# A two-layer decoder in one kernel on one core: another order of the Silu rounds and of the work behind the last context pair

## The chip, the core and the metric

The kernel runs on 1 core of one Trainium2 chip. The time is device microseconds (us) of one execution. Before the change it was 501.37 us, the median of 3 runs (501.33 to 501.39).

## What is computed

The input is 8 sequences of 56 tokens with 256 features each, and a context of 8 x 1500 x 256. Two decoder layers are applied; cut to what matters here:

```
x = x + L0_attn(layernorm(x))                 # causal attention, 16 heads of 128
x = x + L0_xattn(layernorm(x), ctx, mask)     # attention over 1500 context rows, 16 heads of 16
x = x + L0_ffn(layernorm(x))                  # quantised: silu(gate) * up, Hadamard transform, down
x = x + L1_attn(layernorm(x))                 # attention over the batch, for each position of a sequence
x = x + L1_xattn(layernorm(x), ctx)           # y = Z + summary(ctx); layernorm(y) * gamma + beta
x = x + L1_ffn(layernorm(x))                  # h = x @ W1; q = clip(round(10 h)); gelu(q / 10) @ W2
```

In the second layer the "summary" is a decayed sum of the context, projected twice. It is added to the normalised tokens, the sum is normalised again (with gamma and beta), and what comes of it is normalised once more as the input of the last feed-forward layer.

## The kernel before, in words

The 448 tokens lie in 4 tiles of 112 (two sequences each). The kernel has three parts. First comes the first attention, head by head (to about 130 us). Then follow 48 rounds over the context, called pairs (`PAIRS`, from about 142 to 425 us): a unit of 500 context rows is rounded and projected to keys and values, and each of its two pairs is scored, exponentiated, clipped and multiplied into the values. Six rounds go over one sequence, so 12 over one tile. Behind the pairs comes the rest of the last two tiles (425 us to the end), called the tail here.

Nothing is scheduled by a program. Each engine has its instructions written out in order, and waits at semaphores. In round `s` every engine goes through the same list of steps, and for a tile `t` the number `o = s - 12 * (t + 1)` says which step of that tile's second half (context output, feed-forward, second layer) is put into this round. So a tile's steps are spread over the rounds of the next tiles. On ScalarE the functions `first`, `early` and `late` (L582 to L622) hold these steps, on VectorE `early`, `between` and `late` (L1179 to L1221), on TensorE `early` and `late` (L1691 to L1726).

The steps that the change touches:

- `root(k, t)` (L327, ScalarE): Ln and Exp of the variance of normalisation k (5: before the summary, 6: behind it, 7: before the last feed-forward layer). It waits for VectorE's variance (`s_var`). VectorE's `polish(k, t)` (L787) waits for it.
- `add_summary(t)` (L1153), `add_normalised(t)` (L1161) and `normalise7(t)` (L1166), VectorE: the steps around normalisations 5, 6 and 7. The first makes the variance for `root(6, t)`, the second that for `root(7, t)`, the third makes the input `x7n` of the last feed-forward layer.
- `take_k(u, m)` (L1001, VectorE) moves projected keys out of PSUM; TensorE's value projection of the same round waits for it and, in the next round, its scores. `remainder(u)` (L829, VectorE) makes the low part of a context unit for the next round.
- The Silu rounds 16, 28 and 40 (`SILU`): ScalarE loads the Silu table, takes the Silu of one tile's gate values, and loads the table of Ln and Exp back. VectorE takes over a value move and a rounding in these rounds, and the key move (`take_k`) in the rounds behind them (`BEHIND`: 17, 29, 41).
- Step o = 3 of a tile on ScalarE: `move_gB` (L505) and `move_xqT` (L501), two small moves for which TensorE's gate projection (`gate_up(t, 0)`, L1589) waits in the same round. Round 27 holds step 15 of tile 0 and step 3 of tile 1, round 39 those of tiles 1 and 2.
- The first pair of a sequence may only be accumulated once `take_raw` (L986, VectorE) has moved the sum of the sequence before: TensorE's `weighted_values` (L1528) of pairs 18, 30 and 42 wait for that, in rounds 19, 31 and 43.

In the tail ScalarE's list (L652 to L736) changes the function table with `preload_act_table` and `back()`; `gelu(t)` needs the Gelu table, `root` and `softmax_exp` that of Ln and Exp. VectorE's list is L1253 to L1333, TensorE's L1787 to L1895. There `turn_attended` and `project_attended` finish the batch attention, `turn_x7`, `hidden(t, half)` and `hidden_part(t, half)` are the last feed-forward layer of tiles 0 to 2 (up and down), and the last tile goes through it in quarters (L1884 to L1895). `keep_warm(n)` (L1728) runs n matmuls whose result nobody reads.

Of the kernel before, what the change touches and what calls it, by code (L numbers as in the profile page):

```python
# [7 lines left out]
ACT = mybir.ActivationFunctionType  # L8
# [40 lines left out]
def decoder(nc, x, ctx_t, mask, wqk, wvp, wo, hbias, mats, qkv1, proj1, gate, up, down, w1, w2, rows, single, cols,  # L49
            scal, consts, out):  # L50
    with ExitStack() as ctx:
# [272 lines left out]
        def _(act):  # L324
# [257 lines left out]
            def first(t, o):  # L582
                if o == 2:
                    root(2, t)
                if o == 8:
                    move_y2(t)
                if o == 14:
                    root(5, t)

            def early(t, o):  # L590
                if o == 1:
                    move_ctxT(t)
                if o == 3:
                    move_gB(t)
                    move_xqT(t)
                if o == 10:
                    move_tw(t)
                if o == 11:
                    move_xbe(t)
                if o == 16:  # L600
                    root(6, t)
                if o == 18:
                    move_x7T(t)

            def late(t, o):
# [13 lines left out]
                if o == 12:  # L619
                    move_aT(t)  # L620
                if o == 16:
                    root(7, t)  # L622

# [56 lines left out]
            for half in range(2):  # L680
# [7 lines left out]
            move_tw(3)  # L688
            root(5, 2)
            act.wait_ge(s_qkv, 5)  # L690
            nc.scalar.activation(kv1[:, :, 6:8, :].rearrange("p k b e -> p b k e"),
                                 pvb[0:TT, 0:D].rearrange("p (b k e) -> p b k e", b=2, k=2), ACT.Copy).then_inc(s_kve, 1)
            root(6, 2)
            move_xbe(3)
            act.wait_ge(s_zl, 2)
            nc.scalar.activation(hz[1], hz[1], ACT.Relu, bias=low[:, 1:2], scale=-1.0).then_inc(s_zh, 1)
            act.wait_ge(s_zh, 1)
            nc.scalar.activation(hz[1], hz[1], ACT.Identity, bias=low[:, 2:3], scale=-1.0).then_inc(s_z1, 1)
            act.wait_ge(s_var[6], 3)
            move_sy(3)  # L700
            nc.scalar.preload_act_table(ACT.Gelu_apprx_tanh)
            gelu(0)
            gelu(1)
            back()
            softmax_exp(3)
            root(7, 2)
            move_x7T(2)
            move_h(2, 0)
            move_h(2, 1)
            move_aT(3)  # L710
            root(5, 3)
            nc.scalar.preload_act_table(ACT.Gelu_apprx_tanh)
            gelu(2)
            back()
            root(6, 3)
            root(7, 3)
            nc.scalar.preload_act_table(ACT.Gelu_apprx_tanh)
            move_x7T(3)

            def move_quarter(k):  # L720
# [19 lines left out]
        def _(dve):  # L740
# [438 lines left out]
            def early(t, o):  # L1179
# [13 lines left out]
                if o == 12:  # L1193
                    weights(t)
                    attend(t)
                    gather(t)
                if o == 16:
                    add_summary(t)
                if o == 17:
                    normalise7(t)  # L1200

            def between(t, o):
                if o == 2:
                    add_delta(t)
                if o == 8:
                    quantise_hidden(t)

            def late(t, o):
# [9 lines left out]
                if o == 13:  # L1218
                    add_proj(t)
                if o == 16:  # L1220
                    add_normalised(t)  # L1221

            for s in range(PAIRS - 2):
                if s % 2 and s // 2 + 2 < B * UPB:
                    remainder(s // 2 + 2)
                if s in BEHIND:
                    take_k(s // 2 + 1, 1)
                if s in (1, 3, 5):
# [78 lines left out]
            add_proj(2)  # L1307
            add_summary(2)
            dve.wait_ge(s_qkv, 4)
# [4 lines left out]
            below(3)  # L1314
            add_normalised(2)
            weights(3)
            normalise7(2)
            attend(3)
            gather(3)
            clip_hidden(2, 0)  # L1320
            clip_hidden(2, 1)
            last_add(0)
            add_proj(3)
            add_summary(3)
            add_normalised(3)
            last_add(1)
            normalise7(3)
            last_add(2)
            for k in range(4):
                dve.wait_ge(s_z, 7 + k)  # L1330
                link(nc.vector.tensor_scalar(quarter[k], quarter[k], MAGIC + 32767.0, MAGIC - 32768.0, ALU.min, ALU.max))
                nc.vector.tensor_scalar(quarter[k], quarter[k], -MAGIC, 0.1, ALU.add, ALU.mult).then_inc(s_hq, 1)
            last_add(3)  # L1333


        @block.tensor
        def _(pe):
# [522 lines left out]
            last.then_inc(s_sy, 1)  # L1860
            keep_warm(12)
            pe.wait_ge(s_kve, 7)
            hidden_part(0, 0)
            hidden_part(0, 1)
            keep_warm(3)
            turn_x7(2)
            keep_warm(1)
            hidden(2, 0)
            hidden(2, 1)
            keep_warm(4)  # L1870
            turn_attended(3)
            keep_warm(1)
            project_attended(3)
            keep_warm(1)
            pe.wait_ge(s_z, 6)
            hidden_part(1, 0)
            hidden_part(1, 1)
            hidden_part(2, 0)
            hidden_part(2, 1)
            keep_warm(4)  # L1880
            turn_x7(3)
            keep_warm(1)
            pe.wait_ge(s_x7e, 4)
            for f in range(FC):  # L1884
# [3 lines left out]
                if f % 2:  # L1888
                    last.then_inc(s_h, 1)
            for f in range(FC):  # L1890
                if f % 2 == 0:
# [81 lines left out]
```

## Time and profile before

| | |
|---|---|
| median of 3 runs | 501.37 us |
| the profiled execution | 500.37 us |
| its span, first to last instruction | 498.6 us |
| TensorE (PE) busy | 475.3 us, 95% of the span |
| weight loads (PEld) | 406.9 us, 82% |
| VectorE (DVE) busy | 365.3 us, 73% |
| ScalarE (ACT) busy | 321.6 us, 65% |
| mean granted TensorE clock | 0.992 of full speed |
| chain that ended last | PE 69%, DVE 20%, ACT 5%, issue 4%, DMA 1% |

A share of busy time says little about one stage. What a step is worth is read in its stretch: which wait ends last there, and who is idle. In the rows below, PE is TensorE, DVE VectorE, ACT ScalarE; L12 is line 12 of the kernel before.

### The profile page before, as it was taken

The page shows a single profiled execution, that of the slowest core. Times are in us where ns is not written, and L with a number is a line of the kernel's source. Part 1 is how long each engine was busy: PE and PEld are TensorE (multiplying, and loading weights), DVE is VectorE, ACT ScalarE, POOL GpSimd, SP SyncE. Part 2 cuts the span into 40 slices and gives each one's busy share as a digit, 9 for nine tenths or more (in the row PEclk, how much of TensorE's full clock was granted, in tenths as well). Part 3 has the DMA queues.
Part 4 walks back from the last instruction along what each step waited for, and adds up shares of the span by engine and source line. Part 5 has one row for each costly group of instructions (what it writes and reads, how often), then busy time and mean ns, then how long its engine had stood idle before and what let it go on. Part 6 is the DMA issues. An engine that isn't in the chain of part 4 may idle for free.

```text
span 498.6 us, 16397 instructions
## 1 busy us (share of the span) xinstructions
PE 475.3 (95%) x7061; PEld 406.9 (82%) x7067; DVE 365.3 (73%) x820; ACT 321.6 (65%) x591; POOL 4.2 (1%) x15
## 2 busy tenths in 40 slices
PE   7999999999989999999999999899999999896897
PEld 7999999999878888878888888788888788684575
DVE  5576887887658755567966579966969975798973
ACT  4677787877566666677566566666667556445644
POOL 1000000000000000000000000000000000000000
PEclk9999999999999999999999999999999999988999
DMA  6376452200501211111111111111111100000000
GB/s 201 108 254 203 168 166 84 64 23 28 206 1 45 79 50 44 44 44 44 44 44 44 44 44 44 44 44 44 42 44 44 44 3 3 3 1 0 1 11 28
DMA packets 12236, 30.86 MB, mean 62 GB/s; under 512 B 1666, under 2 KB 4867, under 8 KB 11396
## 3 DMA queue, kind: packets, MB, share of 16 engines
q1 hardware_dynamic: 11716, 29.08, 18.2%
q8 instruction: 56, 0.92, 0.7%
q0 software_dynamic: 192, 0.51, 0.3%
q10 hardware_dynamic: 256, 0.23, 0.1%
q14 instruction: 16, 0.13, 0.1%
HBM read 29.35 MB, written 0.46 MB: 60 GB/s over the span
## 4 chain that ended last, share of the span: by engine, by line
PE 69%; DVE 20%; ACT 5%; issue 4%; DMA 1%; DVEq 0%; ACTq 0%
PE psb L1461 10%; PE psb L1451 9%; PE psa L1370 8%; PE psa L1522 8%; PE psb L1540 6%; PE psa L1383 4%; PE pst L1392 4%; PE psb L1423 3%; PE psa L1403 2%; ACT shared L628 2%; DVE shared L998 1%; DVE st L782 1%; PE pst L1607 1%; DVE scratch L972 1%; PE psb L1414 1%
## 5 line engine op out<-in xcount | busy, mean ns | idle before, releaser
L1461 PE MATMUL psb<-wkv,cx 128*125 128x256 f32 x576 | 80.3, 288 | 2.7 <-DVE kx L1004 2.7
L1451 PE MATMUL psb<-cx,wkv 128*128 128x500 f32 x276 | 74.5, 405 | 0.8 <-ACT vmem L471 0.8
L1461 PEld LDWEIGHTS psb<-wkv,cx 128*125 128x125 f32 x576 | 71.0, 186 | 4.9 <-DVE kx L1004 3.0
L471 ACT ACTIVATE vmem<-psb 125x512 f32<-125x512 f32 x45 | 26.8, 596 | 50.1 <-PE psb L1461 49.8
L1451 PEld LDWEIGHTS psb<-cx,wkv 128*128 128x128 f32 x276 | 48.3, 188 | 12.6 <-ACT vmem L471 1.1
L1522 PE MATMUL psa<-qb,kx 32*125 32x112 f32 x1536 | 54.7, 279 | 0.8 <-ACT shared L628 0.6
L998 DVE TENSOR_SCALAR shared<-shared,top 125x896 f32<-125x896 f32 x48 | 30.8, 683 | 32.8 <-ACT shared L628 32.6
L1522 PEld LDWEIGHTS psa<-qb,kx 32*125 32x125 f32 x1536 | 46.3, 183 | 8.3 <-issue 3.5
L628 ACT ACTIVATE shared<-psa 125x1792 f32<-125x1792 f32 x24 | 40.0, 1668 | 17.4 <-PE psa L1522 17.2
L1370 PE MATMUL psa<-cx 128*128 128x448 f32 x192 | 44.5, 382 | 0.7 <-ACT cx L362 0.7
L628 ACT ACTIVATE smem<-psa 125x1792 f32<-125x1792 f32 x23 | 38.3, 1667 | 9.4 <-PE psa L1522 9.4
L998 DVE TENSOR_SCALAR smem<-smem,top 125x896 f32<-125x896 f32 x48 | 30.8, 681 | 16.5 <-ACT smem L628 16.0
L1370 PEld LDWEIGHTS psa<-cx 128*128 128x128 f32 x192 | 36.1, 195 | 3.8 <-DVE cx L797 1.0
L972 DVE CUSTOM_DVE_ANT_0 scratch<-ring,cw 128x500 f32<-128x500 f32 x48 | 32.3, 672 | 0.1
L377 ACT ACTIVATE shared<-shared,negmax 112x112 f32<-112x112 f32 x64 | 24.1, 377 | 10.0 <-DVE negmax L872 10.0
L832 DVE TENSOR_TENSOR cx<-ring,cx 128x1000 fp32r<-128x1000 f32 x24 | 28.7, 1194 | 2.5 <-ACT cx L393 2.0
L464 ACT ACTIVATE kx<-psb,cols_sb 128x500 f32<-128x500 f32 x43 | 28.8, 671 | 2.4 <-PE psb L1451 2.2
L1540 PEld LDWEIGHTS psb<-shared,vmem 125*32 125x32 f32 x1536 | 20.4, 110 | 8.5 <-issue 6.9
L1540 PEld LDWEIGHTS psb<-smem,vmem 125*32 125x32 f32 x1536 | 20.3, 110 | 8.0 <-issue 7.7
L1383 PE MATMUL psa<-wkv,cx 128*112 128x256 f32 x192 | 25.2, 280 | 0.0
L1383 PEld LDWEIGHTS psa<-wkv,cx 128*112 128x112 f32 x192 | 24.4, 174 | 0.7
L1540 PE MATMUL psb<-shared,vmem 125*32 125x56 f32 x1536 | 24.1, 214 | 0.3 <-DVE craw L989 0.3
(350 smaller groups left out, 833.7 us busy)
## 6 DMA issues: line engine op xcount, KB each, us to landing
ring<-ctx_t_dram SPq DMA_DIRECT2D x24, 500.0 KB, 3.4
whd<-wqk_dram SPq DMA_DIRECT2D x16, 256.0 KB, 2.7
qb<-wvp_dram SPq DMA_DIRECT2D x8, 256.0 KB, 2.8
whd<-wo_dram SPq DMA_DIRECT2D x16, 128.0 KB, 2.6
wraw<-w_dram SPq DMA_DIRECT2D x2, 1024.0 KB, 5.8
mats_sb<-mats_dram SPq DMA_DIRECT2D x1, 1536.0 KB, 8.1
wraw<-gate_dram SPq DMA_DIRECT2D x1, 1024.0 KB, 6.8
wraw<-up_dram SPq DMA_DIRECT2D x1, 1024.0 KB, 6.5
```

The source lines that it names most:

```text
L464: nc.scalar.activation(kx[u % 2][:, m, :], bank[:, 0:UT], ACT.Identity, bias=cols_sb[:, 1, m:m + 1]).then_inc(s_ke, 1)
L471: nc.scalar.activation(vu[u % 2][:, 2 * r:2 * r + 2, :, 0:XD], bank[0:CT, :].rearrange("p (t h d) -> p t h d", t=2, d=XD), ACT.Copy).then_ ...
L628: nc.scalar.activation(ex[s % 2], psa[0:CT, :, 0:448], ACT.Exp, scale=0.25).then_inc(s_ex, 1)
L832: nc.vector.tensor_tensor(cx[LO][u % 2][:, :, :], ctxs[u % 3], cx[HI][u % 2][:, :, :].bitcast(F32), ALU.subtract).then_inc(s_cx, 1)
L972: nc.vector.tensor_tensor_reduce(out=wscr[:, c, :], in0=ctxs[u % 3][:, c, :], in1=cw[:, (u % UPB) * UT:(u % UPB + 1) * UT], scale=1.0, sca ...
L998: nc.vector.tensor_scalar(half, half, top[:, pp // 2 // UPB, key:key + 1], 1.0 / ECLIP, ALU.min, ALU.max).then_inc(s_clip, 1)
L1370: last = nc.tensor.matmul(PS[0][:, part, 0:TOK], cq[a][h % 2][:, (c * 2 + part) * P:(c * 2 + part + 1) * P], x0[b][:, c, :], start=(a == b ...
L1383: last = nc.tensor.matmul(A2[0:TT, i * D:(i + 1) * D], x0[b][:, c, t * TT:(t + 1) * TT], wkv[a][:, j % 2, c, :], start=(a == b and c == 0) ...
L1451: last = nc.tensor.matmul(bank[:, 0:UT], wkv[a][:, 0, c, m * P:(m + 1) * P], cx[b][u % 2][:, c, :], start=(a == b and c == 0), stop=(a == ...
L1461: last = nc.tensor.matmul(bank[0:CT, t * D:(t + 1) * D], cx[b][u % 2][:, c, a0:a0 + CT], wkv[a][:, 1, c, :], start=(a == b and c == 0), st ...
L1522: last = nc.tensor.matmul(psa[0:CT, g, t * 224 + c * 112:t * 224 + (c + 1) * 112], kx[u % 2][32 * g:32 * g + 32, c, a0:a0 + CT], qb[32 * g ...
L1540: last = nc.tensor.matmul(pvb[32 * i:32 * i + 32, q * S:(q + 1) * S], vu[u % 2][:, 2 * r + t, 4 * q + i, :], ex[pp % 2][:, g, a0:a0 + S], ...
```

## The change

It has three parts. (1) For tiles 0 and 1 the steps around normalisations 6 and 7 move: on VectorE `add_summary` goes from step 16 to step 15, `add_normalised` from the end of step 16 to the end of step 15, and `normalise7` in step 17 from ahead of the clip of the pair to behind it; on ScalarE `root(6)` goes from step 16 (just ahead of the Silu table) to the front of step 15, `root(7)` from the end of step 16 to the front of step 17. (2) In rounds 17, 29 and 41 VectorE runs `take_k` ahead of `remainder` instead of behind it. (3) In the tail the batch attention of tile 3 goes ahead of the summary, the two normalisations and the last layer of tile 2; two changes of the function table fall away; TensorE's down projection of tile 2 (`hidden_part(2)`) goes behind the last tile's up projection; the numbers of `keep_warm` change.

```diff
@@ ScalarE, first / early / late
+                if o == 15:
+                    root(6, t)
+                if o == 17:
+                    root(7, t)
...
-                if o == 16:
-                    root(6, t)
...
-                if o == 16:
-                    root(7, t)
@@ ScalarE, tail
             root(5, 2)
+            act.wait_ge(s_zl, 2)
+            nc.scalar.activation(hz[1], hz[1], ACT.Relu, bias=low[:, 1:2], scale=-1.0).then_inc(s_zh, 1)
             act.wait_ge(s_qkv, 5)
             nc.scalar.activation(kv1[:, :, 6:8, :].rearrange("p k b e -> p b k e"),
                                  pvb[0:TT, 0:D].rearrange("p (b k e) -> p b k e", b=2, k=2), ACT.Copy).then_inc(s_kve, 1)
-            root(6, 2)
+            nc.scalar.preload_act_table(ACT.Gelu_apprx_tanh)
+            gelu(0)
             move_xbe(3)
-            act.wait_ge(s_zl, 2)
-            nc.scalar.activation(hz[1], hz[1], ACT.Relu, bias=low[:, 1:2], scale=-1.0).then_inc(s_zh, 1)
...
-            act.wait_ge(s_var[6], 3)
-            move_sy(3)
-            nc.scalar.preload_act_table(ACT.Gelu_apprx_tanh)
-            gelu(0)
             gelu(1)
             back()
             softmax_exp(3)
+            root(6, 2)
+            move_sy(3)
+            move_aT(3)
             root(7, 2)
             move_x7T(2)
+            root(5, 3)
             move_h(2, 0)
+            root(6, 3)
             move_h(2, 1)
-            move_aT(3)
-            root(5, 3)
-            nc.scalar.preload_act_table(ACT.Gelu_apprx_tanh)
-            gelu(2)
-            back()
-            root(6, 3)
             root(7, 3)
             nc.scalar.preload_act_table(ACT.Gelu_apprx_tanh)
             move_x7T(3)
+            gelu(2)
@@ VectorE, early / between / late
-                if o == 16:
+                if o == 15:
                     add_summary(t)
-                if o == 17:
-                    normalise7(t)
...
+                if o == 17:
+                    normalise7(t)
...
-                if o == 16:
+                if o == 15:
                     add_normalised(t)
@@ VectorE, the rounds
+                if s in BEHIND:
+                    take_k(s // 2 + 1, 1)
                 if s % 2 and s // 2 + 2 < B * UPB:
                     remainder(s // 2 + 2)
-                if s in BEHIND:
-                    take_k(s // 2 + 1, 1)
@@ VectorE, tail
             add_proj(2)
-            add_summary(2)
             dve.wait_ge(s_qkv, 4)
             spread(3, 0, 6, T1[0:TT, 0:D])
...
             below(3)
-            add_normalised(2)
+            add_summary(2)
             weights(3)
-            normalise7(2)
             attend(3)
             gather(3)
-            clip_hidden(2, 0)
-            clip_hidden(2, 1)
+            add_normalised(2)
+            normalise7(2)
             last_add(0)
             add_proj(3)
             add_summary(3)
+            clip_hidden(2, 0)
             add_normalised(3)
+            clip_hidden(2, 1)
+            normalise7(3)
             last_add(1)
-            normalise7(3)
-            last_add(2)
...
+            last_add(2)
             last_add(3)
```

ScalarE in round 27 (and 39, with the other tile). The two rows of `root(6)` (out `lnv` and `y`) are new; `gB` and `xqT` are the moves for which the gate projection of the next tile waits.

```order
 L628 ACTIVATE smem<-psa 125x1792 [waits s_pv,s_qk]
 L464 ACTIVATE kx<-psb,cols_sb 128x500 [waits s_qk,s_kp]
+L333 ACTIVATE lnv<-mv,eps 112x1 [waits s_var6]
+L337 ACTIVATE y<-lnv 112x1 [waits s_act]
 L507 ACTIVATE gB<-pst 128x112 [waits s_gb]
 L503 ACTIVATE xqT<-pst 128x224 [waits s_xqt]
```

The Ln and the Exp of normalisation 6 now stand ahead of the two moves, and wait for VectorE's variance (`s_var6`).

VectorE from the end of round 28 into round 29 before the change. Out `cx` from `ring,cx` is `remainder`, `kx` is `take_k`, the rows from L790 to L785 are `add_normalised`, L1168 ends `normalise7`.

```order
L827 CAST cx<-ring 128x1000 [waits s_kp,s_cx,s_vp,s_ctx1]
L790 SCALAR_TENSOR_TENSOR yt<-y,nx 112x1 [waits s_rs6]
L792 SCALAR_TENSOR_TENSOR rs<-yt,y 112x1 [waits s_dve]
L1163 SCALAR_TENSOR_TENSOR xs<-wraw,rs,xs 112x256 [waits s_dve]
L782 BN_STATS st<-xs 112x6 [waits s_dve]
L783 BN_AGGR mv<-st 112x2 [waits s_dve]
L785 TENSOR_SCALAR nx<-mv 112x1 [waits s_var7]
L832 TENSOR_TENSOR cx<-ring,cx 128x1000 [waits s_ch,s_dve]
L1004 TENSOR_SCALAR kx<-psb,cols_sb 128x500 [waits s_qk,s_kp]
L790 SCALAR_TENSOR_TENSOR yt<-y,nx 112x1 [waits s_rs7]
L792 SCALAR_TENSOR_TENSOR rs<-yt,y 112x1 [waits s_dve]
L1168 TENSOR_SCALAR wraw<-xs,mv,rs 112x256 [waits s_dve]
```

The same place in the changed kernel (its lines are three lower):

```order
L824 CAST cx<-ring 128x1000 [waits s_kp,s_cx,s_vp,s_ctx1]
L1001 TENSOR_SCALAR kx<-psb,cols_sb 128x500 [waits s_qk,s_kp]
L829 TENSOR_TENSOR cx<-ring,cx 128x1000 [waits s_ch]
L995 TENSOR_SCALAR smem<-smem,top 125x4x224 [waits s_ex]
L995 TENSOR_SCALAR smem<-smem,top 125x4x224
L787 SCALAR_TENSOR_TENSOR yt<-y,nx 112x1 [waits s_rs7]
L789 SCALAR_TENSOR_TENSOR rs<-yt,y 112x1 [waits s_dve]
L1165 TENSOR_SCALAR wraw<-xs,mv,rs 112x256 [waits s_dve]
```

`take_k` now follows the cast of the round before directly, and `remainder`, the clip (out `smem`) and `normalise7` stand behind it.

TensorE near the end of the program before the change. L1782 is `hidden_part` (here that of tile 2), L1675 `turn_x7(3)`, L1886 the up projection of the last tile in quarters.

```order
L1782 MATMUL psa<-wraw,qb 112x256 [waits s_hg]
L1782 MATMUL psa<-wraw,qb 112x256 x3
L1782 MATMUL psa<-wraw,qb 112x256 [waits s_hg]
L1782 MATMUL psa<-wraw,qb 112x256 x3
L1731 MATMUL psb<-wter,identb 128x512 x4
L1675 MATMUL pst<-cst,wraw 128x112 [waits s_x7n]
L1675 MATMUL pst<-cst,wraw 128x112
L1731 MATMUL psb<-wter,identb 128x512
L1886 MATMUL psa<-xnT,wraw 128x112 [waits s_x7e]
L1886 MATMUL psa<-xnT,wraw 128x112 x7
L1886 MATMUL pst<-xnT,wraw 128x112 x4
L1886 MATMUL psb<-xnT,wraw 128x112 x4
```

The same in the changed kernel (L1672 is `turn_x7(3)`, L1879 the up projection, L1779 `hidden_part(2)`, L1888 the down projection of the last tile):

```order
L1672 MATMUL pst<-cst,wraw 128x112 [waits s_x7n]
L1672 MATMUL pst<-cst,wraw 128x112
L1728 MATMUL psb<-wter,identb 128x512
L1879 MATMUL psa<-xnT,wraw 128x112 [waits s_x7e]
L1879 MATMUL psa<-xnT,wraw 128x112 x7
L1879 MATMUL pst<-xnT,wraw 128x112 x4
L1879 MATMUL psb<-xnT,wraw 128x112 x4
L1779 MATMUL psa<-wraw,qb 112x256 [waits s_hg]
L1779 MATMUL psa<-wraw,qb 112x256 x3
L1779 MATMUL psa<-wraw,qb 112x256 [waits s_hg]
L1779 MATMUL psa<-wraw,qb 112x256 x3
L1888 MATMUL pst<-wraw,kx 112x256 [waits s_hg]
```

`hidden_part(2)` went from ahead of `turn_x7(3)` to between the last tile's up and down projections.

## Rows read from the trace of the kernel before

**Rows 1.** Who waited for whom, TensorE in the pairs, 140 to 430 us

```profile
PE psb L1461 <- DVE kx L1004: 2.7, 2, 1.5
```

**Rows 2.** Timeline of ScalarE, rounds 27 and 28: start, us, instruction, idle time before it

```profile
300.60 0.26 ACT L507 ACTIVATE gB<-pst 128x112 f32<-128x112 f32 x1 [0.62 <-PE pst L1580]
301.16 0.36 ACT L503 ACTIVATE xqT<-pst 128x224 bf16<-128x224 bf16 x1 [0.30 <-PE pst L1573]
...
306.66 0.30 ACT L333 ACTIVATE lnv<-mv,eps 112x1 f32<-112x1 f32 x1
306.99 0.20 ACT L337 ACTIVATE y<-lnv 112x1 f32<-112x1 f32 x1
```

**Rows 3.** Timeline of VectorE, rounds 27 to 30

```profile
301.82 1.27 DVE L998 TENSOR_SCALAR smem<-smem,top 125x896 f32<-125x896 f32 x2
...
304.61 0.21 DVE L790 SCALAR_TENSOR_TENSOR yt<-y,nx 112x1 f32<-112x1 f32 x1
...
306.03 0.18 DVE L783 BATCH_NORM_AGGREGATE mv<-st 112x2 f32<-112x6 f32 x1
...
312.48 1.20 DVE L832 TENSOR_TENSOR cx<-ring,cx 128x1000 fp32r<-128x1000 f32 x1 [0.28 <-DVE nx L785]
...
323.83 0.38 DVE L989 COPY craw<-psb 128x224 f32<-128x224 f32 x1
```

**Rows 4.** Timeline of TensorE, rounds 27 to 31

```profile
302.45 0.96 PE L1585 MATMUL pst<-xqT,wter 128*128 128x112 bf16 x16
...
310.35 1.62 PE L1451 MATMUL psb<-cx,wkv 128*128 128x500 f32 x6
...
314.38 1.69 PE L1461 MATMUL psb<-wkv,cx 128*125 128x256 f32 x12 [1.49 <-DVE kx L1004]
...
324.26 0.99 PE L1540 MATMUL psb<-shared,vmem 125*32 125x56 f32 x64 [0.26 <-DVE craw L989]
```

**Rows 5.** Timeline of VectorE, rounds 17 and 18

```profile
237.22 0.74 DVE L1004 TENSOR_SCALAR kx<-psb,cols_sb 128x500 f32<-128x500 f32 x1 [0.91 <-PE psb L1451]
...
246.68 0.39 DVE L989 COPY craw<-psb 128x224 f32<-128x224 f32 x1
```

**Rows 6.** Timeline of TensorE, round 19

```profile
247.43 0.99 PE L1540 MATMUL psb<-shared,vmem 125*32 125x56 f32 x64
```

**Rows 7.** Timeline of VectorE, tail

```profile
459.05 0.22 DVE L790 SCALAR_TENSOR_TENSOR yt<-y,nx 112x1 f32<-112x1 f32 x1 [0.31 <-ACT y L337]
...
471.20 2.28 DVE L1131 TENSOR_TENSOR wraw<-p,kv 112x2048 f32<-112x2048 f32 x1
...
475.85 0.39 DVE L1172 TENSOR_SCALAR qb<-qb 128x448 f32<-128x448 f32 x1
```

**Rows 8.** Timeline of TensorE, tail

```profile
451.44 0.37 PE L1768 MATMUL pst<-identb,mats_sb 112*128 112x112 bf16 x4 [2.65 <-DVE mats_sb L1298]
...
458.59 1.12 PE L1840 MATMUL pst<-qkv_sb,x4T 128*112 128x256 f32 x4 [0.73 <-ACT tw L530]
...
472.21 3.83 PE L1687 MATMUL psa<-xnT,wraw 128*128 128x112 f32 x32 [0.23 <-ACT xnT L562]
...
482.67 3.71 PE L1782 MATMUL psa<-wraw,qb 128*112 128x256 f32 x16 [0.35 <-ACT qb L580]
...
488.54 2.04 PE L1886 MATMUL psa<-xnT,wraw 128*128 128x112 f32 x16 [0.23 <-ACT xnT L562]
...
492.20 3.62 PE L1893 MATMUL pst<-wraw,kx 128*112 128x256 f32 x16
```

**Rows 9.** Timeline of ScalarE, tail

```profile
476.07 0.63 ACT L566 ACTIVATE qb<-psa,magic 128x448 f32<-128x448 f32 x1 [1.15 <-PE psa L1687]
...
480.37 1.28 ACT L712 ACT_TABLE_LOAD   x1
```

**Rows 10.** Engines by stretch: us, busy PE, PEld, DVE, ACT, POOL, PEclk, DMA share, GB/s

```profile
313.00:316.00 3.00, 1.62 (x12) 1.48 (x12) 2.93 (x7) 1.13 (x1) 0.00 (x0) 1.00 0.03 8
452.00:458.00 6.00, 5.30 (x24) 3.14 (x25) 4.68 (x14) 3.57 (x9) 0.00 (x0) 0.72 0.00 0
```

More of the change, by code:

```diff
@@ L1860, in _ @@
             last.then_inc(s_sy, 1)
-            keep_warm(12)
+            keep_warm(2)
             pe.wait_ge(s_kve, 7)
@@ L1864, in _ @@
             hidden_part(0, 1)
-            keep_warm(3)
+            keep_warm(8)
+            turn_attended(3)
+            keep_warm(1)
+            project_attended(3)
+            keep_warm(6)
             turn_x7(2)
@@ L1869, in _ @@
             hidden(2, 1)
[L1870 to L1874, printed above, removed]
             pe.wait_ge(s_z, 6)
@@ L1877, in _ @@
             hidden_part(1, 1)
-            hidden_part(2, 0)
-            hidden_part(2, 1)
-            keep_warm(4)
             turn_x7(3)
@@ L1889, in _ @@
                     last.then_inc(s_h, 1)
+            hidden_part(2, 0)
+            hidden_part(2, 1)
             for f in range(FC):
```

## The prediction

> **What bounds the kernel.** Three views were read, in this order. First the page's strips: TensorE is busy in nearly every slice up to the end of the pairs, so in that stretch a change of order can bring only what TensorE waits. Second, who waited for whom in the pairs: the largest entry is TensorE waiting for `take_k`, two waits, 2.7 us together, the longer one 1.5 us [rows 1]. It stands in round 29, ahead of the value projection [rows 4]. All else that TensorE waits in the pairs comes in pieces of 0.5 us or less. Third, the timelines of the three engines around that wait. There the reader should see that TensorE's wait is not the whole bound: VectorE works without a break from the clip in round 27 to `take_raw` in round 30 (its only idle row in between is 0.28 us, ahead of `remainder`) [rows 3], and TensorE again waits for it, 0.26 us, before pair 30 [rows 4]. A TensorE that gets through round 29 sooner meets `take_raw` at the same time, as long as VectorE has the same list to do. In the tail the chain alternates between engines; there the instructions are followed one by one. A measurement of this kernel can tell about 0.2%, 1.0 us, from no change.
>
> **Part 1, step 15 instead of 16 (rounds 27 and 39).** Nothing is added on any engine; the same instructions stand elsewhere, and no DMA is issued by the moved steps. What is new is a wait: ScalarE's `root(6)` for the variance that `add_summary` makes in the same round. VectorE comes to `add_summary` when `remainder` is done, at 301.82, where the clip starts now; its variance comes 1.60 us into it (304.61 to the end of the aggregate at 306.21), so at 303.42 [rows 3]. Ln and Exp take 0.53 us together, so ScalarE is free at 304.0 [rows 2]. Behind them are queued `gB` (0.26) and `xqT` (0.36), which before began at 300.60 and 301.16, as soon as TensorE had their inputs [rows 2]. They now end at 304.6, and the gate projection, which waits for both and began at 302.45 [rows 4], begins at 304.65: **2.2 us** later on TensorE. Behind TensorE's stalled gate projection is queued everything else of its list, scores of pair 28 first; ScalarE's exponentials wait for these, so all engines move.
>
> Could the stall be worth nothing? Only if TensorE were waiting later anyway. It was, 1.5 us in round 29, and that is what part 2 removes; so the two are taken together.
>
> **Part 2, `take_k` ahead of `remainder`.** In round 29 `take_k` needs TensorE's key projection, which ended at 310.35 + 1.62 = 311.97 [rows 4] and now ends 2.2 us later, at 314.2. VectorE waits there with `remainder`, the clip and all behind it queued. Before, it began this piece of its list (`remainder` first, which needs nothing of TensorE) at 312.48 and reached `take_raw` at 323.83 [rows 3]. From `take_k` to `take_raw` the instructions are the same in another order, 11.35 us. They now begin at 314.2, 1.7 us later; `take_raw` and with it pair 30 on TensorE (324.26) come **1.7 us** late. TensorE's wait of 1.5 us for `take_k` is gone: it reaches pair 30 only 0.7 us late and waits the other 1.0 us there.
>
> Rounds 39 to 43 repeat this with tiles 1 and 2. The removed wait is 2.7 - 1.5 = 1.2 us there [rows 1], 0.3 less to set against the stall, so **2.0 us**.
>
> Round 17 has part 2 alone, since tile 0 has no tile ahead of it. `take_k` waited 0.91 us for TensorE there, until 237.22, with `remainder` done in the meantime [rows 5]. Now `remainder` stands behind it: 1.1 us (the 1.20 of its row less the overlap with its neighbour) later for all that follows up to `take_raw`, which ended at 247.07 [rows 5]. Pair 18 started at 247.43 [rows 6], so 0.4 us of it is covered by slack and **0.7 us** is left. Bounds: 0, if the slack is a little longer, and 1.1.
>
> **Part 3, the tail.** VectorE's list from `add_summary(2)` to the end of `gather(3)` took 459.05 to 475.85, 16.80 us without a break [rows 7]. `normalise7(2)`, which feeds the last feed-forward layer of tile 2, came ahead of `attend(3)`, at 471.20 [rows 7]. Now it is the last of the same instructions. The list begins with the products of the batch attention, as soon as the queries are projected, at 458.59 + 1.12 = 459.7 [rows 8], so it ends at 476.5; and between `add_normalised(2)` and `normalise7(2)` the weights no longer stand, so VectorE waits for `root(7, 2)`, Ln and Exp of 0.5 us [rows 2]. That gives 477.0, **5.8 us later** than 471.20.
>
> TensorE's chain from there to the end: `hidden(2)` starts 1.0 us behind that point, as before (472.21) [rows 8], at 478.0; 3.83 us of it to 481.85; the move of its last half on ScalarE, 0.63 and a wait of some hundredths [rows 9], to 482.5; `hidden_part(1)`, 3.71 [rows 8], to 486.2. There `turn_x7(3)` can follow at once if VectorE has the last tile ready by then. VectorE takes `add_proj(3)` directly behind `normalise7(2)` and `last_add(0)`, at some 477.3, and from there its list is as before but for the two clips of tile 2, which stand where it waited for ScalarE's table visit; so I take the tile as ready, and nothing as left over of the two loads of 1.28 us that fall away [rows 9]. In no case can the turn come before 486.2. Turn and move take some 0.9 us (a little less than the 1.0 above), to 487.1, where before the up projection began at 488.54 [rows 8]: 1.4 us won. But behind it now stands `hidden_part(2)`. Up projection 3.7 (488.54 to 492.20), `hidden_part(2)` 3.7, down projection 3.6 [rows 8]: 498.1, against 492.20 + 3.62 = 495.8 before. **2.3 us** later. Bounds: were there no waits at all on TensorE from 478.0 on, the five blocks (3.83, 3.71, 3.7, 3.7, 3.6) alone would end at 496.5, so at least 0.7 us late; above, the clock (below).
>
> **The sum.** 0.7 + 1.7 + 2.0 + 2.3 = 6.7 us. The profiled execution took 500.37, so 507.1; the median of the runs shown is 1.0 us above it, so 501.37 + 6.7 = **508.1 us**.
>
> **Clock, weighed.** Half clock is 1.2 instead of 2.4 GHz. After a TensorE wait of 2.65 us (before 451.44) [rows 8] the granted clock over 452 to 458 was 0.72, which is 0.28 x 6 = 1.7 us of full-clock work lost; around the 1.5 us wait it stayed at 1.00 [rows 10]. The new waits of 2.2 us, in rounds 27 and 39, lie between; a third, ahead of `turn_attended(3)` in the tail, is of like size. So each costs nothing or about 1.7 us. I take nothing for the sum, since the 1.5 us wait is the nearest in place (it stands in the same rounds) and not far in size.
> The Trainium skill ("TensorE: Matmul & The Clock Gate", part 1) says that the throttled clock is the default and recent activity releases it, which speaks against a change that opens new idle stretches; by that rule alone all three would be followed by half clock, and the sum would be 5.1 us more, 513.2. The rows agree for the wait of 2.65 us and not for that of 1.5.
>
> **Rivals.**
> - *The clock falls* behind one or more of the new waits: 1.7 us each, 509.8 to 513.2. For: the row of 2.65 us. Against: that of 1.5 us. Chance 0.30.
> - *A smaller loss*: ScalarE's stall is partly covered, or TensorE's tail closes up; round 17 costs nothing (-0.7) and the tail only its lower bound (-1.6): 505.8, and with half the stall in the pairs 504. Chance 0.12.
> - *Faster: the two waits of TensorE in the pairs and the two table loads go, and nothing takes their place.* 2.7 us [rows 1] and 2.6 us [rows 9]: 496.1. This decides itself at one point, ScalarE's row of `gB`: `root(6)` would have to be through by 300.60, 3.4 us earlier than worked out; ScalarE is idle only 0.62 us ahead of that row [rows 2]. And in the tail `hidden_part(2)` would have to find TensorE idle. Chance 0.05.
> - *Nothing moves*: gains and losses cancel, or the reordered list is waited for elsewhere anyway, 501.4. Chance 0.04.
>
> **How the numbers follow.** The forecast, 506.5 to 509.5, has the remaining 0.49. Low 505.0 leaves out the two last rivals and part of the smaller loss; high 511.8 takes in one fall of the clock and two, not three: some 0.17 is left out. Faster by over 0.2%: 0.05. Within 0.2%: 0.04. Slower: 0.91.
>
> **What would show it.** ScalarE's timeline in round 27: Ln of normalisation 6 directly behind the key move, ending some 3.5 us behind it, with idle time released by VectorE's variance. TensorE: idle of about 2 us before the gate projections of rounds 27 and 39, released by `xqT`; none for `take_k`; about 1 us before pairs 30 and 42. VectorE: idle of about 2 us before `take_k` in rounds 17, 29 and 41. In the tail: `hidden(2)` 5.8 us later against the tail's start, `hidden_part(2)` running between two dense blocks up to the end. The prediction is wrong if the gate projection of round 27 starts on time, or if pair 30 comes no later than before against pair 26, or if the up projection of the last tile starts over 3.6 us earlier against the end of the pairs.

## The result, and the profile of the changed kernel

The changed kernel took 508.04 us (median of 4 runs, 507.12 to 509.15), the kernel before 501.35 us on the same chip: 1.0137 times the time, interval 1.0115 to 1.0158, so 6.7 us slower. 508.1 had been forecast. A second series gave 1.0161 (1.0140 to 1.0182). Its profiled execution spans 506.5 us, against 498.6. VectorE's and TensorE's lines in the changed kernel are three to seven lower than before, ScalarE's in the pairs the same.

Who waited for whom, TensorE of the changed kernel in the pairs (us in total, times, longest), answers to [rows 1]:

```profile
PE pst L1582 <- ACT xqT L503: 3.7, 2, 1.8
PE psb L1448 <- ACT vmem L471: 2.6, 3, 1.6
PE psb L1537 <- DVE craw L986: 1.1, 2, 0.7
```

The waits for `take_k`, 2.7 us, are gone. In their place stand 3.7 us ahead of the gate projections, 2.6 us ahead of the key projection (0.8 before; `vmem` L471 is ScalarE's value move) and 1.1 us for `take_raw` (0.3 before). ScalarE of the changed kernel in round 27, to be read beside [rows 2]:

```profile
305.11 0.29 ACT L333 ACTIVATE lnv<-mv,eps 112x1 f32<-112x1 f32 x1 [3.49 <-DVE mv L780]
305.44 0.20 ACT L337 ACTIVATE y<-lnv 112x1 f32<-112x1 f32 x1
305.54 0.24 ACT L507 ACTIVATE gB<-pst 128x112 f32<-128x112 f32 x1
305.69 0.35 ACT L503 ACTIVATE xqT<-pst 128x224 bf16<-128x224 bf16 x1
```

ScalarE stands idle for 3.49 us, waiting for VectorE's variance, with the two moves queued behind. VectorE in round 29 ([rows 3]), then TensorE in rounds 27 to 31 ([rows 4]) and round 43:

```profile
315.66 0.74 DVE L1001 TENSOR_SCALAR kx<-psb,cols_sb 128x500 f32<-128x500 f32 x1 [1.68 <-PE psb L1448]
```

```profile
306.09 0.96 PE L1582 MATMUL pst<-xqT,wter 128*128 128x112 bf16 x16 [1.85 <-ACT xqT L503]
...
316.47 1.70 PE L1458 MATMUL psb<-wkv,cx 128*125 128x256 f32 x12
...
327.45 0.99 PE L1537 MATMUL psb<-shared,vmem 125*32 125x56 f32 x64 [0.38 <-DVE craw L986]
...
404.59 1.63 PE L1448 MATMUL psb<-cx,wkv 128*128 128x500 f32 x6 [1.57 <-ACT vmem L471]
```

The value projection (316.47) no longer waits for `take_k`; now VectorE waits 1.68 us for TensorE there, and pair 30 (327.45) is late all the same. TensorE in the tail, [rows 8]:

```profile
478.52 0.41 PE L1658 MATMUL pst<-cst,xn 112*128 112x112 f32 x2 [1.58 <-DVE xn L1141]
...
479.38 2.00 PE L1664 MATMUL pst<-proj_sb,xnT 128*112 128x256 f32 x4 [0.23 <-ACT xnT L558]
481.17 2.31 PE L1728 MATMUL psb<-wter,identb 128*128 128x512 bf16 x6
...
484.12 3.83 PE L1684 MATMUL psa<-xnT,wraw 128*128 128x112 f32 x32 [0.23 <-ACT xnT L562]
...
496.68 3.62 PE L1779 MATMUL psa<-wraw,qb 128*112 128x256 f32 x16
500.13 3.62 PE L1888 MATMUL pst<-wraw,kx 128*112 128x256 f32 x16
```

`hidden(2)` starts at 484.12, and `hidden_part(2)` (496.68) runs between the last tile's two projections. Two rows read otherwise than expected: `project_attended` (L1664) took 2.00 us, and the six matmuls of `keep_warm` 2.31. In the kernel before, `project_attended` of the same tile took 1.12 us:

```profile
477.54 1.12 PE L1667 MATMUL pst<-proj_sb,xnT 128*112 128x256 f32 x4 [0.23 <-ACT xnT L558]
```

Engines by stretch of the changed kernel, columns as in [rows 10]; the granted clock is 0.64:

```profile
480.00:484.00 4.00, 3.89 (x13) 1.68 (x11) 2.72 (x10) 0.79 (x4) 0.00 (x0) 0.64 0.10 29
```

Laid against the kernel before instruction by instruction, TensorE is 0.8 us late already at round 16, 1.6 from pair 18 on, 3.2 at pair 30, 5.1 at pair 42, and the last down projection 7.9 us late. The code is the same up to round 16, so the order of the steps does not explain the first 0.8 us; what does is not shown (last section).

### The profile page after: what moved, and what is told of

Same layout as the page of the kernel before. It is cut to its first block, busy times and chain, and to the rows that moved or that the text cites. A ratio compares the mean times of both kernels' runs of the same rounds, so it can differ in the third digit from the quotient of the medians.

```text
span 506.5 us, 16375 instructions
## 1 busy us (share of the span) xinstructions
PE 476.0 (94%) x7053; PEld 407.5 (80%) x7059; DVE 365.5 (72%) x820; ACT 318.0 (63%) x589; POOL 4.2 (1%) x15
## 4 chain that ended last, share of the span: by engine, by line
PE 72%; DVE 19%; ACT 5%; issue 3%; DMA 1%; SPq 0%; DVEq 0%; ACTq 0%
PE psb L1448 10%; PE psb L1458 10%; PE psa L1519 8%; PE psa L1367 8%; PE psb L1537 6%; PE psa L1380 4%; PE pst L1389 3%; PE psb L1420 3%; PE psa L1400 2%; ACT shared L628 2%; PE psa L1779 1%; DVE shared L995 1%; PE pst L1582 1%; PE pst L1604 1%; PE psb L1411 1%
## 5 line engine op out<-in xcount | busy, mean ns | idle before, releaser
L471 ACT ACTIVATE vmem<-psb 125x512 f32<-125x512 f32 x45 | 26.8, 596 | 48.5 <-PE psb L1458 48.2
L393 ACT ACTIVATE cx<-ring 128x1000 fp32r<-128x1000 f32 x21 | 21.8, 1038 | 6.9 <-DMA ring<-ctx_t_dram 6.9
```

Of the source, the lines that this page charges most:

```text
L471: nc.scalar.activation(vu[u % 2][:, 2 * r:2 * r + 2, :, 0:XD], bank[0:CT, :].rearrange("p (t h d) -> p t h d", t=2, d=XD), ACT.Copy).then_ ...
```

## The experiments

Each was timed in five rounds beside the kernel before; ratios are to that. 1 us is 0.0020, and differences in us are taken from the ratios; those of the medians differ from them by up to 0.5. A forecast is compared by what it lies above or below the kernel before.

**Part 1 alone** (the steps of normalisations 6 and 7).

```diff
@@ ScalarE
-  early o == 16: root(6, t);  late o == 16: root(7, t)
+  first o == 15: root(6, t);  first o == 17: root(7, t)
@@ VectorE
-  early o == 16: add_summary(t);  late o == 16: add_normalised(t);  early o == 17: normalise7(t)
+  early o == 15: add_summary(t);  late o == 15: add_normalised(t);  between o == 17: normalise7(t)
```

> The kernel before with part 1 alone (the steps around normalisations 6 and 7 moved, in rounds 27 to 29 and 39 to 41); key move and tail as before. Theory (the stall of ScalarE's root(6) costs only what VectorE's list does not already cost): the gate projections of rounds 27 and 39 wait some 1.9 us, as in the changed kernel, but VectorE's remainder fills most of that time in rounds 29 and 41, so that pairs 30 and 42 come 0.5 to 0.9 us late each: some 502.8 us, 502.2 to 503.4. Rival A (each wait of TensorE counts in full): about 1.9 us twice, 505.1. Rival B (the stall is wholly covered): 501.4.

Measured: 502.98 us, 1.0045 (1.0028 to 1.0063), 2.2 us. The gate projections waited 3.7 us together, and pairs 30 and 42 came 2.0 and 1.4 us later against the rounds ahead of them, more than I had expected. In round 27 part of it was the clock, which fell behind the wait (0.57 over 305 to 309):

```profile
305.01 1.52 PE L1585 MATMUL pst<-xqT,wter 128*128 128x112 bf16 x16 [1.84 <-ACT xqT L503]
306.46 2.03 PE L1522 MATMUL psa<-qb,kx 32*125 32x112 f32 x32
```

These took 0.96 and 1.14 us elsewhere in the same run. Between the theory and rival A, then: `remainder` filled some of the stall, not most.

**Part 2 alone.**

```diff
+                if s in BEHIND:
+                    take_k(s // 2 + 1, 1)
                 if s % 2 and s // 2 + 2 < B * UPB:
                     remainder(s // 2 + 2)
-                if s in BEHIND:
-                    take_k(s // 2 + 1, 1)
```

> The kernel before with part 2 alone (take_k ahead of remainder in rounds 17, 29 and 41). Theory (VectorE's list up to take_raw is the bound in these rounds): the waits of TensorE for take_k in rounds 29 and 41, 2.7 us together, go, but TensorE waits as much ahead of pairs 30 and 42, so nothing is won there; round 17 costs 0.8 us, as read in the changed kernel: some 502.1 us, 501.6 to 502.5. Rival A (the waits for take_k were worth what they show): 2.7 us less and 0.8 more, 499.4. Rival B (round 17 costs nothing either): 501.4 or a little less.

Measured: 500.98 us, 1.0004 (0.9996 to 1.0013), 0.2 us, the lower edge of the theory's span (0.2 to 1.1). The waits for `take_k` went almost wholly, TensorE gained 1.06 us up to pair 29, and all of it was lost ahead of pair 30, in 0.84 us of wait for the value move and 0.33 for `take_raw`. Round 17 cost 0.8 us in the profile. So of those 2.7 us of waiting, the largest entry of the view, some 0.6 were worth anything (0.8 less the 0.2 measured; 0.2 to 1.0 by the interval).

**Parts 1 and 2 together, the tail as before** (the two diffs above).

> The kernel before with parts 1 and 2 together and the tail as before. Alone, part 1 cost 2.2 us and part 2 0.2. Theory (the two meet: with take_k ahead of remainder, VectorE waits idle for the late key projection, which in part 1 alone remainder fills): more than the sum, 3.7 to 4.4 us above the kernel before. Rival (the parts add up): 2.0 to 2.8 above; the rest of the changed kernel's loss would then lie in the tail.

Measured: 503.74 us, 1.0057 (1.0041 to 1.0074), 2.9 us: just above the rival's span, below the theory's, so no meeting of the parts is shown. The pairs cost 2.9 us, not the 4.4 of the forecast.

**Part 3 alone** (all of the change behind the pairs, its core here).

```diff
@@ VectorE
-            add_summary(2)
...
-            add_normalised(2)
+            add_summary(2)
             weights(3)
-            normalise7(2)
             attend(3)
             gather(3)
...
+            add_normalised(2)
+            normalise7(2)
```

> The kernel before with part 3 alone (the order of the tail). Theory (normalise7(2) behind the batch attention starts the last layer of tile 2 later): 2.3 to 2.9 us more than before, 503.6 to 504.3; on TensorE hidden(2) starts 6 to 7 us later than before and hidden_part(2) runs between the last tile's two projections. Rival A (the loss of the changed kernel lies in the pairs, and the tail only shows what came late from them): 501.4 to 502. Rival B (the granted clock behind the wait for the attended sums makes the difference): over 504.5 in runs in which it falls at both waits.

Measured: 503.33 us, 1.0060 (1.0041 to 1.0079), 3.0 us, just above the theory's span. TensorE of this kernel in the tail; the block of queries, to which the tail is tied, started 0.44 us later than before:

```profile
478.51 3.83 PE L1684 MATMUL psa<-xnT,wraw 128*128 128x112 f32 x32 [0.23 <-ACT xnT L562]
...
487.49 2.04 PE L1879 MATMUL psa<-xnT,wraw 128*128 128x112 f32 x16 [0.45 <-ACT xnT L562]
...
494.61 3.62 PE L1888 MATMUL pst<-wraw,kx 128*112 128x256 f32 x16
```

Less the 0.44, `hidden(2)` starts 5.9 us later than in [rows 8], the up projection 1.5 us earlier, the last block 2.0 us later: the tail's chain as it was forecast (5.8, 1.4, 2.3). The clock fell here too, behind the wait of 2.07 us ahead of L1854 (0.51 over 464 to 468), but at no cost to the end: from the block of queries to `turn_attended(3)` it is 15.6 us, as in the changed kernel, and TensorE does not wait there, where it waited 1.58 us in the changed kernel. No run undoes the moves of the tail one by one.

This run also showed a thing of the pairs, which are the same code here as before. TensorE came 0.94 us later behind pair 42. ScalarE's cast of a context unit, which waits for its load, in the kernel before and in this one, and the wait of TensorE that follows:

```profile
397.70 1.04 ACT L393 ACTIVATE cx<-ring 128x1000 fp32r<-128x1000 f32 x1 [1.71 <-DMA ring<-ctx_t_dram]
```

```profile
399.52 1.62 PE L1451 MATMUL psb<-cx,wkv 128*128 128x500 f32 x6 [0.52 <-ACT vmem L471]
```

```profile
398.85 1.04 ACT L393 ACTIVATE cx<-ring 128x1000 fp32r<-128x1000 f32 x1 [2.64 <-DMA ring<-ctx_t_dram]
```

```profile
400.67 1.63 PE L1448 MATMUL psb<-cx,wkv 128*128 128x500 f32 x6 [1.46 <-ACT vmem L471]
```

The load was issued at 393.49 and at 393.70, so it took 4.2 and 5.2 us up to the cast. The kernel whose wait of 2.65 us is filled (below), again with the pairs unchanged, was 0.74 us late at the same place. The profiled run of before had an early load.

**The changed kernel with `root(6)` behind the two moves.**

```diff
@@ ScalarE, first
-                if o == 15:
-                    root(6, t)
@@ ScalarE, early, behind move_gB and move_xqT
+                if o == 15:
+                    root(6, t)
```

> The changed kernel with one thing undone: ScalarE's root(6) of step 15 stands behind move_gB and move_xqT instead of ahead of them; VectorE's order stays as changed. Theory (ScalarE's wait for the variance holds back the two moves, and with them TensorE): the gate projections of rounds 27 and 39 wait for nothing new, pairs 30 and 42 come as in the kernel before or within 0.3 us of it, so 3.4 us of the loss go: some 504.6 us, 504.0 to 505.2. Rival A (VectorE's order, add_summary ahead of the clip, is what makes the pairs late): 507 to 508. Rival B (the wait only moves to the value move behind root(6)): 506 to 507.

Measured: 506.11 us, 1.0116 (1.0098 to 1.0135). The theory's 504.6 is missed: this is 5.8 us above the kernel before, in the span of rival A (5.6 to 6.6), which blames VectorE's order. The first gate projection is on time, but a second wait was hidden behind the first. VectorE in round 28, of the kernel before and of this one, then ScalarE and TensorE of this one:

```profile
303.61 1.08 DVE L1051 TENSOR_TENSOR whd<-pst,gB 128x896 f32<-128x896 f32 x1
```

```profile
309.67 1.09 DVE L1048 TENSOR_TENSOR whd<-pst,gB 128x896 f32<-128x896 f32 x1
```

```profile
310.79 0.95 ACT L512 ACTIVATE whd<-whd 128x896 f32<-128x896 f32 x1 [1.21 <-DVE whd L1048]
```

```profile
310.81 0.96 PE L1582 MATMUL pst<-xqT,wter 128*128 128x112 bf16 x16 [0.71 <-DVE whd L1048]
```

`scale_gate` (L1051 before, L1048 here) comes 6.1 us later, 4.7 of it beyond the 1.4 by which this run was late in round 26, because `add_summary` and `add_normalised` stand ahead of it on VectorE. The Silu and the second gate projection wait for it, and pairs 30 and 42 come 1.0 us late instead of 1.6 and 1.9.

**The same, with `add_normalised` back at step 16, behind `scale_gate`.**

```diff
@@ VectorE, late
-                if o == 15:
+                if o == 16:
                     add_normalised(t)
```

> The variant of the changed kernel whose root(6) stands behind the two moves, and with add_normalised back at the end of step 16, behind scale_gate, on VectorE; add_summary stays at step 15. Theory (what was left of the loss in the pairs there came from add_normalised ahead of scale_gate: the gate projection of round 28 waited 0.71 us for it, and the key projection 0.36 us for the value move): both waits go, take_k waits about 1.1 us less in rounds 29 and 41, pairs 30 and 42 come on time: 2 us less than that variant, 3.0 to 3.9 us above the kernel before. Rival (the bound is the number of instructions on VectorE, so pairs 30 and 42 stay where they were): as that variant, 5.3 to 5.8 above.

Measured: 504.82 us, 1.0088 (1.0069 to 1.0108), 1.4 us less than the variant above and just over the forecast span. Both waits are gone, `scale_gate` stands 1.8 us earlier against round 26, pair 30 comes within 0.15 us of its place, and pair 42 0.45 late. So ScalarE's wait and VectorE's order made the loss in rounds 27 to 31 between them.

**Fill the wait of 1.58 us in the tail** (the changed kernel).

```diff
             hidden_part(0, 1)
-            keep_warm(8)
+            keep_warm(14)
             turn_attended(3)
```

> The changed kernel with 14 instead of 8 matmuls of keep_warm ahead of turn_attended(3) in the tail, where TensorE waited 1.58 us and the granted clock was 0.64 over the 4 us behind it; each such matmul took 0.21 us, so 6 more take 1.3 us of the wait. Theory (the clock fell because of that wait, and it set the end: project_attended took 2.00 us instead of 1.12 and keep_warm(6) 2.31): the clock stays up there, and hidden(2) comes 1.2 to 1.7 us earlier against the block of queries, so 5.2 to 5.8 us above the kernel before instead of 6.7, with a smaller spread. Rival A (the fall stems from the wait of 2.07 us ahead of it, not from this one): as the changed kernel, 6.7 above. Rival B (the matmuls come too late and push the turn): more than 6.7 above.

Measured: 507.63 us, 1.0125 (1.0105 to 1.0146), 6.3 us: between the theory's span and rival A, and it can't be told from the first series of the changed kernel. So both were run once more on one chip.

> The changed kernel once more, for a time on the same chip as the next one: 6.7 us above the kernel before, 5.8 to 7.9. Its tail either shows the granted clock down behind the wait for the attended sums, with project_attended at 2.0 us, or not, at 1.1; with it the run is some 1.7 us longer.

> The changed kernel with 14 instead of 8 matmuls ahead of turn_attended(3), once more, beside the changed kernel itself. Theory (the wait of 1.58 us lets the clock fall in most runs): 1 to 1.7 us less than the changed kernel. Rival (it fell in the one profiled run, and in few others): within 0.6 us of it.

Measured: the changed kernel 509.16 us, 1.0161 (1.0140 to 1.0182); filled 507.09 us, 1.0129 (1.0109 to 1.0149): 1.6 us less, the intervals overlapping by 0.0009. So the times alone do not settle it. The granted clock of these two runs over the 4 us behind the turn, first of the changed kernel, then filled:

```profile
478.00:482.00 4.00, 3.77 (x11) 1.94 (x12) 3.28 (x11) 0.85 (x3) 0.00 (x0) 0.60 0.00 0
```

```profile
478.00:482.00 4.00, 3.45 (x16) 1.72 (x16) 3.24 (x13) 1.21 (x4) 0.00 (x0) 1.00 0.00 0
```

From `turn_attended(3)` to `hidden(2)` it is 5.60 us in both profiles of the changed kernel and 3.91 in both of the filled one: in the profiles this clock fall is on the path and costs 1.7 us. The wait of 2.07 us ahead of it, rival A's, is there in all four.

**The kernel before with its wait of 2.65 us filled.**

```diff
             hidden(1, 1)
-            keep_warm(2)
+            keep_warm(12)
             for half in range(2):
                 turn_xq23(half)
```

> The kernel before with 12 instead of 2 matmuls of keep_warm ahead of the wait of 2.65 us in the tail (10 more, 2.1 us). Theory (that wait is what lets the clock fall to 0.72 over 452 to 458, at a price of up to 1.7 us, of which the profile of the changed kernel, where it did not fall, gave back 0.6): 0.5 to 1.5 us faster. Rival (the clock's loss there is hidden by other engines, or it falls all the same): no change within 0.3 us.

Measured: 500.74 us, 0.9990 (0.9979 to 1.0001): 0.5 us less, between 1.1 and nothing, so at the lower edge of the theory at best. The clock stayed at 1.00 over 450 to 460 in its profile.

**The steps moved later instead of earlier.** With these, `turn_x7` waits for the next tile's quantised hidden values, and the next tile's `project_qkv` for `move_x7T`, since they share a PSUM bank.

```diff
@@ the kernel before
-  o == 16: root(6, t), add_summary(t), add_normalised(t), root(7, t);  o == 17: normalise7(t);  o == 18: turn_x7(t), move_x7T(t)
+  o == 19: add_summary(t);  o == 20: root(6, t), add_normalised(t);  o == 21: root(7, t), normalise7(t), turn_x7(t), move_x7T(t)
```

> The kernel before with the steps around normalisations 6 and 7 of tiles 0 and 1 moved the other way: add_summary to the end of step 19, root(6) and add_normalised to step 20, root(7), normalise7, turn_x7 and move_x7T to step 21 (rounds 31 to 33 and 43 to 45); nothing else changed. Theory (VectorE's list between rounds 27 and 30 is what makes TensorE wait there, so taking 5.3 us of work out of it must pay what putting it earlier did not): TensorE's waits for take_k and take_raw, 2.7 and 0.5 us, go for the most part, and the moved steps find VectorE idle in rounds 32 and 33 (3 us in each): 2 to 3 us faster than the kernel before. Rival A (the wait is only passed on, to the load of the context ring or to the moved steps' new place): no change, within 0.5 us. Rival B (ScalarE's roots stall the exponentials in the new rounds): 1 to 2 us slower.

Measured: 497.35 us, 0.9920 (0.9904 to 0.9935): 4.0 us faster than before (3.2 to 4.8), more than the 2 to 3 forecast, and so faster than both kernels. VectorE and TensorE in rounds 29 to 31 of this kernel:

```profile
313.23 0.74 DVE L1004 TENSOR_SCALAR kx<-psb,cols_sb 128x500 f32<-128x500 f32 x1 [0.91 <-PE psb L1451]
```

```profile
314.04 1.69 PE L1461 MATMUL psb<-wkv,cx 128*125 128x256 f32 x12
...
323.44 0.99 PE L1540 MATMUL psb<-shared,vmem 125*32 125x56 f32 x64
```

TensorE waits neither for `take_k` nor for `take_raw`; each of rounds 27 to 31 and 39 to 43 wins 2.0 us in the profile, and the moved steps give back 0.4 us each behind them.

**The same, with its wait in the tail filled.**

```diff
             hidden(1, 1)
-            keep_warm(2)
+            keep_warm(10)
```

> The kernel with the steps moved later (4.0 us faster than the kernel before) with 10 instead of 2 matmuls of keep_warm ahead of the wait of 2.00 us in the tail (8 more, 1.7 us). Theory (the clock falls behind that wait, as its profile shows, where the turns and the down projection of the last tile took 1.22 and 1.91 us instead of 0.74 and 1.22): 0.3 to 1.2 us faster than without, so 4.3 to 5.2 us below the kernel before. Rival (as in the kernel before, where filling the wait brought 0.2 to 0.5 us): no difference that can be told, 3.5 to 4.5 below.

Measured: 496.90 us, 0.9924 (0.9909 to 0.9939): no difference that can be told.

## Why the prediction was right, point by point

The total, 6.7 us, was right in part by luck: two terms were off and made each other good.

- **Part 1's stall.** Right in place and size. The wait ahead of the gate projections is 1.85 us and they come 2.0 us late (2.2 forecast); Ln follows the key move and waits for VectorE's variance. What the step did not name is the second mechanism on VectorE, `scale_gate` behind `add_summary` and `add_normalised`. It was hidden behind the stall, so the sum did not need it, but undoing the stall alone showed it.
- **Part 2's trade, rounds 27 to 31.** Right: the wait for `take_k` goes, VectorE waits 1.7 us for the key projection, and pair 30 is 1.55 us late against 1.7. TensorE does not wait where it was said to: of the 1.0 us forecast ahead of pair 30, only 0.38 stands there, and 0.83 ahead of the key projection of round 31, whose value move comes behind ScalarE's cast of a context unit, and so behind that unit's load. Both hang on VectorE's list, for the load is issued when VectorE's `weigh` (L972 before) is done: from that issue to pair 30 it is 7.4 us in the twelve profiles that leave the steps in rounds 27 to 30, in whatever order.
- **Round 17.** 0.8 us against 0.7, in every profile with part 2.
- **Rounds 39 to 43, +2.0: mis-sized.** "0.3 less to set against the stall" took `take_raw` for what ends the wait before pair 42. What ended it was the load of a context unit, already before the change: the row at 399.52 above, 0.52 us, lay in the stretch and was passed over. VectorE's list itself came late much as forecast, 1.8 us more than at pair 30 (the load was issued at 398.51 instead of 393.49), but the kernel before was held up there by the load's own time. In the profiles the term reads 1.85, but the load of the profiled run of before came 0.7 to 0.9 us earlier than in two later runs of the same pairs. Timed, both parts together cost 2.9 us (2.1 to 3.7) where the three terms came to 4.4, which leaves some 0.6 for this one.
- **The tail, +2.3.** Right by steps: with part 3 alone, where no clock fall is on the path, `hidden(2)` comes 5.9 us later, the end 2.0.
- **The clock, taken as 0: wrong in the tail.** The third wait, there 1.58 us, let the clock fall, at the price the rival had, 1.7 us. The Trainium skill ("TensorE: Matmul & The Clock Gate", part 1) has the throttled clock as the default, released by recent activity; the trace fits that behind the third wait (0.64 over 480 to 484), while rounds 27 and 39 of the changed kernel stayed at 1.00, so that all three would be followed by half clock was more than came.

By the profiles: 0.8 start, 0.8, 1.55, 1.85 and 2.9 for the tail (about 1.9 of order and 1.7 of clock, less 0.7 because the clock did not fall behind the wait ahead of L1765, as it had before [rows 8, 10]) make the 7.9 us between the spans. Timed, the pairs (2.9) and the tail (3.0) alone make 5.9 us, against 6.7 and 8.1 in the two series of the changed kernel; the clock fall behind the wait of 1.58 us, which only the whole has on its path, is of the size of the rest.

## What to carry to other kernels

The largest wait in the view was worth little by itself, because VectorE's list up to the next meeting point was full: take work out of that list, into rounds where the engine idles, rather than reorder it. A small activation that waits for another engine must not stand ahead of moves that TensorE needs. When a meeting point comes later, look at every wait in the stretch, short ones too, and at how a load's time varies between runs.

## What was not expected of the hardware

**The clock does not follow the length of the wait.** Behind 1.84 us in round 27 (part 1 alone) it was 0.57 over 305 to 309, behind 1.85 us at the same place in the changed kernel 1.00 over 306 to 310. In the tail it was 0.72 behind 2.65 us before [rows 10], 1.00 over 455 to 459 behind 2.56 (parts 1 and 2), and 0.57 over 449 to 453 behind 2.00 (the steps moved later). Over all profiles, it fell within 4 us behind one of the twelve waits of 1.84 or 1.85 us ahead of gate projections, and behind ten of the fourteen waits of 1.2 us ahead of `spread_scale(3)` in the tail (L1580 before). What decides it was not found.

**The first 25 us differ between profiled runs of the same code.** All fourteen profiled runs have the same instructions up to round 16. There the ten profiles of kernels with moved steps, earlier or later, are 0.4 to 1.4 us behind that of the kernel before, and the other three (parts 2 and 3 alone, the kernel before with its wait filled) within 0.2. Much of it is seen in the first projection. Its 12 matmuls in the kernel before, the next head's 12 there, and the first 12 in the changed kernel:

```profile
10.00 4.11 PE L1370 MATMUL psa<-cx 128*128 128x448 f32 x12 [0.72 <-ACT cx L362]
...
16.05 2.68 PE L1370 MATMUL psa<-cx 128*128 128x448 f32 x12
```

```profile
9.80 4.82 PE L1367 MATMUL psa<-cx 128*128 128x448 f32 x12 [0.73 <-ACT cx L362]
```

The granted clock as the profile gives it reads 1.00 over 0 to 25 of the kernel before, though the same 12 matmuls took half as long again there as later; over 0 to 12.5 and 12.5 to 25 of the changed kernel it reads 0.84 and 0.89. So its rows from before some 16 us are not to be compared between runs. Whether the moved steps cause the late start, or chance does, stays open.

**One load's time varies at one place.** The context load ahead of round 31 took 3.4 to 3.6 us from issue to cast in all fourteen profiles. The one ahead of round 43 took 4.2 to 5.2 us in the four that leave the key move as it was and the steps no later (before, parts 1 and 3 alone, before with its wait filled), 3.5 to 4.3 in the eight with part 2, and 3.2 to 3.3 in the two with the steps moved later. Why was not found.
